# Deformable attention with experts on one core: front with eight TensorE taps and piece work between the rounds, last stage in eight pieces over two queues

### What does this kernel compute?

```python
q = _gconv1x1(xn, qw)
off = conv_general_dilated(qg, off_dw_w, (4, 4), ((1, 1), (1, 1)), feature_group_count=DH)   # 6 x 6 taps
off = gelu(off + off_dw_b)
off = tanh(einsum('bchw,oc->bohw', off, off_pw_w)) * OFF_SCALE
...
kv = _grid_sample(xn.reshape(b * GROUPS, DH, H, W), vgrid_scaled)
k = _gconv1x1(kv, kw)
v = _gconv1x1(kv, vw)
...
pos = grid_q[:, :, None, :] - grid_kv[:, None, :, :]
bias = sign(pos) * log1p(abs(pos))
bias = relu(bias @ cpb_w1 + cpb_b1)
bias = relu(bias @ cpb_w2 + cpb_b2)
bias = (bias @ cpb_w3 + cpb_b3)
sim = einsum('bhid,bhjd->bhij', qh, kh) + bias
attn = softmax(sim, axis=-1)
...
```

### What does the change do?

TensorE takes eight taps instead of six, and VectorE spreads its 28 over three accumulators. The log offsets are computed two rounds earlier, with an early activation of `Ln`, and the pieces are computed between the rounds. SyncE waits for the pieces alone, and the loads of `yp` move into the loop's block. ScalarE copies the sampled values ahead of the table activation. The last stage goes in eight pieces of 256 tokens; SyncE and ScalarE issue the reads in turn, every piece has its own place in `o_cm` and its own bank of PSUM.

```diff
 Q_PHASE = HQ // DS + 1
-PE_TAPS = 6
+PE_TAPS = 8
 ACT_HATS = (1, 4, 6)
...
         diag_w = lay(PE_TAPS, P)
-        acc = lay(2, G * JG, JW)
+        acc = lay(3, G * JG, JW)
         off = lay(G, JG, JW)
...
                 load_offsets(sp, 0, 0)
-                sp.wait_ge(kv_ready, 4)
+                sp.wait_ge(kv_ready, 2)
                 for r, (_, piece) in enumerate(PIECES):
...
                 sp.wait_ge(edges_clear, 1)
-                for b in range(NB):
-                    load_pieces(sp, b, b)
...
-                pe.wait_ge(kv_ready, 2)
+                pe.wait_ge(kv_ready, 3)
                 pe.wait_ge(th_ready, 2 * NB * NI)
...
                 last.then_inc(kv_done, 1)
-                pe.wait_ge(kv_ready, 3)
+                pe.wait_ge(kv_ready, 4)
                 pe.wait_ge(act_kept, JS + 3)
...
                     if kt == U_AFTER:
+                        nc.scalar.activation(warm_f, ident[:, 0:1], ACT.Ln, bias=1.0)
                         act.wait_ge(pos_ready, 1)
...
                         nc.scalar.activation(mag, mag, ACT.Ln, bias=1.0).then_inc(mag_ready, 1)
-
-                act.wait_ge(u_ready, 1)
-                nc.scalar.activation(u16(0), pos.rearrange("p u w -> p (u w)"), ACT.Copy).then_inc(act_kept, 1)
-                act.wait_ge(kv_ready, 1)
-                nc.scalar.activation(u16(1), u_rest, ACT.Copy).then_inc(act_kept, 1)
+                    if kt == U_AFTER + 2:
+                        act.wait_ge(u_ready, 1)
+                        nc.scalar.activation(u16(0), pos.rearrange("p u w -> p (u w)"), ACT.Copy).then_inc(act_kept, 1)
+                    if kt == U_AFTER + 4:
+                        act.wait_ge(kv_ready, 1)
+                        nc.scalar.activation(u16(1), u_rest, ACT.Copy).then_inc(act_kept, 1)
+
+                act.wait_ge(kv_ready, 3)
+                nc.scalar.activation(twice(1), kv.rearrange("p c (g u) -> p c g u", g=JG), ACT.Copy).then_inc(act_kept, 1)
                 act.wait_ge(u_loaded[0], 16 * 2 * JS)
                 nc.scalar.activation(tab[0][1], tab[0][1], ACT.Identity, scale=negs[:, 0:1], bias=negs[:, 1:2])
-                act.wait_ge(kv_ready, 2)
-                nc.scalar.activation(twice(1), kv.rearrange("p c (g u) -> p c g u", g=JG), ACT.Copy).then_inc(act_kept, 1)
                 act.wait_ge(kv_done, 2)
...
                         dve.wait_ge(edge_kept, NB * NI)
-                    if n < 2:
+                    if n < 3:
                         nc.vector.tensor_scalar(acc[:, n], tap(k), w, None, ALU.mult).then_inc(tap_done, 1)
                     else:
-                        dve.wait_ge(tap_done, n - 1)
-                        nc.vector.scalar_tensor_tensor(acc[:, n % 2], tap(k), w, acc[:, n % 2], ALU.mult, ALU.add
+                        dve.wait_ge(tap_done, n - 2)
+                        nc.vector.scalar_tensor_tensor(acc[:, n % 3], tap(k), w, acc[:, n % 3], ALU.mult, ALU.add
                                                        ).then_inc(tap_done, 1)
...
                 link(nc.vector.tensor_tensor(acc[:, 0], acc[:, 0], acc[:, 1], ALU.add))
+                link(nc.vector.tensor_tensor(acc[:, 0], acc[:, 0], acc[:, 2], ALU.add))
                 dve.wait_ge(conv_done, 1)
...
                         nc.vector.tensor_tensor(hat[:, kt % 2], wx, d, ALU.mult).then_inc(hat_ready, 1)
-                    if kt == U_AFTER - 1:
+                    if kt == U_AFTER - 2:
                         dve.wait_ge(pix_in, 16)
...
                                                        ALU.mult, ALU.add).then_inc(pos_ready, 1)
-                    if kt == U_AFTER + 1:
+                    if kt == U_AFTER - 1:
                         dve.wait_ge(mag_ready, 1)
                         nc.vector.tensor_tensor(pos, mag, sgn, ALU.mult).then_inc(u_ready, 1)
-
-                dve.wait_ge(act_kept, JS + 1)
-                nc.vector.tensor_tensor(u_rest, pos.rearrange("p u w -> p (u w)"), u16(0), ALU.subtract
-                                        ).then_inc(kv_ready, 1)
+                    if kt == U_AFTER + 2:
+                        dve.wait_ge(act_kept, JS + 1)
+                        nc.vector.tensor_tensor(u_rest, pos.rearrange("p u w -> p (u w)"), u16(0), ALU.subtract
+                                                ).then_inc(kv_ready, 1)
+                    if kt == U_AFTER + 4:
+                        dve.wait_ge(act_kept, JS + 2)
+                        nc.vector.tensor_tensor(u16(2), u_rest, u16(1), ALU.subtract).then_inc(kv_ready, 1)
+
                 dve.wait_ge(samp_done, KT)
...
                 nc.vector.tensor_copy(twice(0), sampled).then_inc(kv_ready, 1)
-                dve.wait_ge(act_kept, JS + 2)
-                nc.vector.tensor_tensor(u16(2), u_rest, u16(1), ALU.subtract).then_inc(kv_ready, 1)
                 dve.wait_ge(kv_done, 1)
...
+                for b in range(NB):
+                    load_pieces(sp, b, b)
                 for dst, n in ((out_wt[:], "out_wt"), (mlp1_t, "mlp1_t"), (mlp2_t, "mlp2_t")):
...
         yg = lay(NT, C)
-        o_cm = lay(CT, 2, IB)
+        o_cm = lay(CT, TOK)
         assert lay.at <= xf_at
...
                 esem(n) for n in "dve_e e_turned e_kept y_done y_kept rest_loaded f_ready f_turned f_kept".split())
-            stored = [esem(f"stored{i}") for i in range(2)]
+            stored = esem("stored")
             loaded = [esem(f"loaded{i}") for i in range(IN_RING // 2)]
             sent = [esem(f"sent{i}") for i in range(OUT_RING)]
+            z_in = loaded + [esem(f"z_in{i}") for i in range(len(loaded), NT // 2)]
             block = moe.enter_context(nc.Block())
...
                 return JOBS.index(("full", e))
+
+            def z_rows(i):
+
+                return z_dram[2 * i * P:(2 * i + 2) * P].rearrange("(t p) c -> p t c", p=P)
...
                     sp.wait_ge(sent[i], 16 * ((NJ - 1 - i) // OUT_RING + 1))
-                for n in range(NBK):
-                    sp.dma_start(yg[:, n * TB:(n + 1) * TB],
-                                 z_dram[n * IB:(n + 1) * IB].rearrange("(t p) c -> p t c", p=P)).then_inc(loaded[n], 16)
-                for n in range(NBK):
-                    b, h = divmod(n, NI)
-                    sp.wait_ge(f_kept, n + 1)
-                    sp.dma_start(out[b].rearrange("(c p) n -> p c n", p=P)[:, :, h * IB:(h + 1) * IB],
-                                 o_cm[:, :, n % 2]).then_inc(stored[n % 2], 16)
-                for i in range(2):
-                    sp.wait_ge(stored[i], 16 * (NBK // 2))
+                for i in range(0, NT // 2, 2):
+                    sp.dma_start(yg[:, 2 * i:2 * i + 2], z_rows(i)).then_inc(z_in[i], 16)
+                for i in range(NT // 2):
+                    b, r = divmod(2 * i * P, HW)
+                    sp.wait_ge(f_kept, i + 1)
+                    sp.dma_start(out[b].rearrange("(c p) n -> p c n", p=P)[:, :, r:r + 2 * P],
+                                 o_cm[:, :, 2 * i * P:(2 * i + 2) * P]).then_inc(stored, 16)
+                sp.wait_ge(stored, 16 * (NT // 2))
...
                                          ACT.Copy).then_inc(e_kept, 1)
-                for n in range(NBK):
-                    act.wait_ge(f_turned, n + 1)
-                    if n >= 2:
-                        act.wait_ge(stored[n % 2], 16 * (n // 2))
-                    nc.scalar.activation(o_cm[:, :, n % 2], ps[:, 4 + 2 * (n % 2):6 + 2 * (n % 2), :],
-                                         ACT.Copy).then_inc(f_kept, 1)
+                for i in range(OUT_RING):
+                    act.wait_ge(sent[i], 16 * ((NJ - 1 - i) // OUT_RING + 1))
+                for i in range(1, NT // 2, 2):
+                    act.dma_start(yg[:, 2 * i:2 * i + 2], z_rows(i)).then_inc(z_in[i], 16)
+                for i in range(NT // 2):
+                    act.wait_ge(f_turned, i + 1)
+                    nc.scalar.activation(o_cm[:, :, 2 * i * P:(2 * i + 2) * P],
+                                         ps[:, i, :].rearrange("p (c n) -> p c n", c=CT), ACT.Copy).then_inc(f_kept, 1)
...
                 pe.wait_ge(y_kept, NJ)
-                for n in range(NBK):
-                    if n >= 2:
-                        pe.wait_ge(f_kept, n - 1)
-                    pe.wait_ge(f_ready, TB * (n + 1))
-                    for ct in range(CT):
-                        for t in range(TB):
-                            last = pe.transpose(ps[:, 4 + 2 * (n % 2) + ct, t * P:(t + 1) * P],
-                                                yg[:, n * TB + t, ct * P:(ct + 1) * P], ident)
+                for i in range(NT // 2):
+                    for t in range(2):
+                        pe.wait_ge(f_ready, 2 * i + t + 1)
+                        for ct in range(CT):
+                            last = pe.transpose(ps[:, i, (ct * 2 + t) * P:(ct * 2 + t + 1) * P],
+                                                yg[:, 2 * i + t, ct * P:(ct + 1) * P], ident)
                     last.then_inc(f_turned, 1)
...
```

(2 more changed lines are left out.)

### What did one profiled run look like?

One profiled execution on the slowest core, in us unless ns is written; L12 is line 12 of the kernel. 1 busy time (PEld: TensorE's weight loads), 2 busy tenths in 40 slices (PEclk: granted clock), 3 DMA queues, 4 the chain that ended last, 5 costly groups with the idle time before them and its releaser, 6 DMA issues. The chain is left out here.

```text
span 1219.9 us, 24276 instructions
## 1 busy us (share of the span) xinstructions
PE 1101.7 (90%) x9912; PEld 479.7 (39%) x9912; DVE 1022.1 (84%) x1324; ACT 936.6 (77%) x1120; POOL 133.9 (11%) x102
## 2 busy tenths in 40 slices
PE   5359999999999999999999999999899978988563
PEld 3212222332332323323233233232488866766343
DVE  7779999999999999999999999999455558888443
ACT  3659999999999999999999999999745533554321
POOL 0010110101101101011011010100000021022152
PEclk9579999999999999999999999999899999999677
DMA  3161010110101101101011010500000010002044
GB/s 111 45 231 30 6 36 1 36 35 2 36 1 36 36 2 36 35 2 36 2 35 36 1 36 15 174 2 1 1 1 1 1 69 1 2 19 101 16 124 159
DMA packets 25516, 47.29 MB, mean 39 GB/s; under 512 B 5188, under 2 KB 13073, under 8 KB 24511
## 3 DMA queue, kind: packets, MB, share of 16 engines
q1 hardware_dynamic: 23680, 42.50, 11.7%
q0 software_dynamic: 1728, 3.25, 0.8%
HBM read 35.12 MB, written 12.10 MB: 39 GB/s over the span
## 5 line engine op out<-in xcount | busy, mean ns | idle before, releaser
L878 DVE SCALAR_TENSOR_TENSOR front_arena<-t_tm,cols_sb 128x1024 f32<-128x1024 f32 x512 | 641.4, 1297 | 9.6 <-PEq L806 9.1
L824 PE MATMUL ps<-front_arena,pbw_sb 64*64 64x512 f32 x4096 | 483.8, 601 | 14.2 <-DVE front_arena L887 10.4
L920 ACT ACTIVATE front_arena<-ps,cols_sb 128x1024 f32<-128x1024 f32 x384 | 421.3, 1121 | 38.8 <-PE ps L824 38.8
L824 PEld LDWEIGHTS ps<-front_arena,pbw_sb 64*64 64x64 f32 x4096 | 135.8, 132 | 355.9 <-ACT front_arena L920 222.3
L844 PE MATMUL ps<-front_arena,pbw_sb 128*32 128x512 f32 x2048 | 246.1, 598 | 0.0
L908 ACT ACTIVATE front_arena<-front_arena 128x1024 f32<-128x1024 f32 x224 | 237.8, 1062 | 8.8 <-DVE front_arena L878 8.8
L920 ACT ACTIVATE front_arena<-ps,pb_merged 128x1024 f32<-128x1024 f32 x128 | 145.0, 1133 | 0.0
L790 POOL TENSOR_SCALAR t_tm<-t_tm,negs 128x1024 f32<-128x1024 f32 x15 | 69.1, 4610 | 629.2 <-DMA t_tm<-log_offsets 629.1
L887 DVE TENSOR_SCALAR front_arena<-front_arena 128x1024 f32<-128x1024 f32 x160 | 109.1, 682 | 0.0
L844 PEld LDWEIGHTS ps<-front_arena,pbw_sb 128*32 128x32 f32 x2048 | 53.4, 109 | 128.6 <-issue 78.6
L831 PE MATMUL ps<-yp,alpha 64*64 64x512 bf16 x512 | 50.7, 376 | 0.0
(11 more groups left out here) (257 smaller groups left out, 1211.7 us busy)
## 6 DMA issues: line engine op xcount, KB each, us to landing
t_tm<-log_offsets SPq DMA_DIRECT2D x64, 256.0 KB, 4.7
expert_in<-front_arena SPq DMA_DIRECT2D x4, 514.0 KB
tail_arena<-expert_in SPq DMA_DIRECT2D x16, 128.5 KB, 2.2
x_cm<-in_x_cm SPq DMA_DIRECT2D x2, 1024.0 KB, 6.2
mlp_w_sb<-in_mlp_t SPq DMA_DIRECT2D x2, 1024.0 KB, 7.5
ew_a_sb<-in_ew_t SPq DMA_DIRECT2D x1, 2048.0 KB, 13.1
token_out<-front_arena SPq DMA_DIRECT2D x4, 512.0 KB
mlp_w_sb<-in_ew_t SPq DMA_DIRECT2D x1, 2048.0 KB, 7.3
```

The source lines that it names most:

```text
L824: last = pe.matmul(ps[i * HID:(i + 1) * HID, bank(s) + j, :], w2[r], h1[r, i * IB:(i + 1) * IB], start=True, stop=not merged(s))
L878: nc.vector.scalar_tensor_tensor(z1[:, s % Z_RING], tab[b][0][:, f, :].unsqueeze(1).to_broadcast([P, W, W]), cols[:, C_W1:C_W1 + 1], tab[b ...
L920: nc.scalar.activation(h2[:, s % H2_RING].rearrange("p j n -> p (j n)"), ps[:, bank(s):bank(s) + 2, :].rearrange("p a n -> p (a n)"), ACT. ...
```

### How fast was the old version?

| | before |
|---|---|
| median of three runs | 1223.95 us (1221.34 to 1226.43) |
| the profiled execution | 1221.66 us, span 1219.9 us |
| TensorE busy | 1101.7 us (90%) |
| VectorE busy | 1022.1 us (84%) |
| ScalarE busy | 936.6 us (77%) |
| start of the loop's first VectorE instruction (line 878) | 71.53 us |
| first read of `token_out` issued (line 1858) | 1202.25 us |

### Faster or slower?

The edit saved 0.76% of the run time.

The changed kernel takes 1215.23 us (median of seven runs, 1213.57 to 1217.30), the kernel before 1226.04 us in the same series (1221.34 to 1227.91). The ratio is 0.9924 with a 95% interval of 0.9909 to 0.9938; of 1224 us that is 9.3 us less (7.6 to 11.1). The two medians lie 10.8 us apart, but the seven runs of the kernel before spread over 6.6 us, so the interval is the safer figure.

A forecast was written before the change was run, and what follows sets the result against it. The prediction took the start of the loop plus the length of the last stage as the bound, leaving the loop alone. About 6 us from the front and 3.5 to 4 from the end made 10 us: 1214 us, range 1208 to 1219.

The forecast's parts named there:

- SyncE is the last to leave the front, and then ScalarE sets the start: Front: piece loads hold SyncE to 70.42 us; issued after the block, SyncE ends near 63 to 64, 3.8 us gained.
- the order of the copy and the table activation: Front, ScalarE: the copy no longer stands behind a table activation that waited for a transfer; 2.5 us gained.
- the logarithm inside the rounds: Front: logarithm and piece arithmetic move into the rounds, VectorE waiting some 1.8 us for the logarithm; about 1 us lost.
- Two taps fewer on VectorE: Front: 0.58 us per tap, with one accumulator more to add and one tap as plain multiply; 0.9 us gained.
- a third accumulator: Front, VectorE: not counted on to speed up the taps themselves; if it did, up to 4 us more.
- The extra taps on TensorE: Front: the taps added on TensorE are hidden; no time was counted for them.
- Front: Everything ahead of the long loop: the loop was to start earlier by about 6 us in sum.
- Last stage: End of kernel: last eviction ends near 1213 us instead of 1216.6; 3.5 to 4 us gained, all on the path.
- the first piece: Last stage: with eight pieces, the first one read lands perhaps 1 us earlier.
- The wait for a store: Last stage: the last eviction started only at 1215.62 us, waiting for a store to free its half; room for all ends this.
- The way to a slower end: Loop: first merged step waits over 10 us for late piece loads, giving 1227 us; chance of slower 0.03.

### Why was the prediction right?

Forecast were 1214 us in a range of 1208 to 1219, 10 us less than before. Measured were 1215.23 us and 9.3 us less (7.6 to 11.1). The main cause is that the loop over 512 steps starts 7.1 us earlier, at 64.47 us instead of 71.53; with the new front alone the kernel took 7.7 us less (ratio 0.9937, 0.9920 to 0.9954). The second is a last stage of 14.7 us instead of 17.65; alone it gave 2.8 us (ratio 0.9977, 0.9964 to 0.9990).

- *SyncE is the last to leave the front, and then ScalarE sets the start: 3.8 us.* Right. SyncE issued the loads of the pieces until 70.42 us, ScalarE was done at 66.59. With only those loads moved into the loop's block, the loop started at 67.99 and the kernel took 3.9 us less (2.4 to 5.5). That made SyncE (67.17) and ScalarE (66.97) nearly equal, so the rest of the gain needed both to end earlier.
- *ScalarE gets 2.5 us from the order of the copy and the table activation, less 1 us for the logarithm inside the rounds.* Right for the first: the copy now follows its input by 0.45 us instead of 2.92, 2.5 us less. The second was over-sized: VectorE did wait 1.92 us for the logarithm (1.8 forecast), but from the storage of the points to the end of the rounds it took only 0.5 us more (21.75 instead of 21.22). Its idle time there did not grow (5.6 us instead of 5.7), as it waits less for ScalarE elsewhere; it was busy for 0.6 us more, one subtraction of the pieces that used to come behind the rounds.
- *Two taps fewer on VectorE: 0.9 us, and nothing from a third accumulator.* The point storage was issued at 37.47 us instead of 38.24: 0.8 us. A tap starts 0.59 us after the one ahead of it with three accumulators (11.77 us for 20) and 0.58 with two; its mean length went from 675 to 693 ns. The dependence between taps was not what set their pace. The extra taps on TensorE were hidden, as forecast: VectorE adds TensorE's sum without a wait.
- *Front about 6 us.* Measured 7.1. The last of the two to end moved by 6.4 us (70.42 to 64.04), near the sum of 6.2; the other 0.7 is that the loop follows 0.43 us behind ScalarE, where it had followed 1.11 us behind SyncE's last issue.
- *Last stage 3.5 to 4 us.* Mis-sized: 3.0. The last eviction ended 3.2 us earlier, counted from the first read. Of this the first piece gave 0.5 us, not 1, with 256 KB pieces on two queues, and VectorE's sixteen steps took 0.15 us longer. Then 0.2 us went back behind the last eviction (3.48 us instead of 3.26). The wait for a store did end: with room for all four old pieces and nothing else, the last eviction ended 1.6 us earlier, but the stage was 1.0 us shorter, since the last stores then crowd (3.85 us behind the last eviction instead of 3.26). The smaller pieces, each with its own PSUM bank, and the second queue gave the other 2.0; with all reads on SyncE's queue the stage took 15.5 us, so the queue is 0.8 of it. These shares come from one trace each and are too small for the timed runs.
- *The way to a slower end: the loop's first merged step waits over 10 us for the late piece loads, behind offset tables and weights.* It did not come: the first matmul that reads them started 9.5 us into the loop, where it had started at 9.1, and no trace shows a wait for them. The premise was wrong in part: they are issued from 64.31 us, ahead of the weights (67.51 us).

The Trainium skill, "DMA: Bandwidth & Descriptors", section "Issuing engines are not separate DMA queues", says that starting transfers on several engines saves only the issuing sequencer's time. The traces agree: eight reads were issued in 3.96 us on one engine and in 2.0 us on two, and the gain was 0.8 us.

One thing the prediction did not have: the two profiled executions differ by 5.5 us, not by 10. Behind the loop TensorE's granted clock was 0.72 instead of 0.93 for the same 134 matmuls, which were busy for 22.05 us instead of 17.21, and the stretch took 30.4 us instead of 25.9. Three traces with the new front had 0.72, 0.72 and 0.88 there, over 30.4, 30.4 and 27.3 us; five with the old front had 0.87 to 0.93, over 25.9 to 26.4 us. From its first VectorE instruction the loop took the same time in all eight (811.2 to 811.4 us to a mark just behind it), so the earlier start was not lost in the loop but behind it, in some traces. With the old front, too, the whole way from the loop's start to the first read differed by 3.2 us between traces. The profiled execution of before (1221.66 us) was among the quickest of its kernel, whose runs went to 1227.91. The timed runs show the gain of both ends; whether the new front regularly loses one or two microseconds to the clock was not settled.

### What carries over to other kernels?

Where stages are divided by a point that all engines must pass, compare the ends of all queues there, the one that only issues transfers included: what the next stage needs late can be issued behind the point, and the gain stops at the second-last engine. In a final stage follow the chain from the last read to the last store; finer pieces with room of their own shorten the end by what no longer waits, minus the crowding of the last stores. When a pair of traces contradicts the timed runs, compare them stage by stage, and look at the clock of unchanged work before blaming the change.

### What did the runs show of the hardware?

- The same work reaches the last stage at different times. In four traces of kernels with equal work ahead of it, the first read was issued at 1201.89, 1202.25, 1203.66 and 1204.96 us. In 19 runs of the kernel before, the four longest (1225.78 to 1227.72 us) had a mean granted clock of 0.946 to 0.948, the others 0.948 to 0.955. In the 5 us that begin 10 us ahead of the last addition of the MLP the clock was 1.00 in the two early ones, 0.70 and 0.66 in the two late ones. The Trainium skill, "TensorE: Matmul & The Clock Gate", Part 1, says that the gate follows how busy TensorE has lately been and is not reset when a kernel starts, so that one kernel sees it switch at other places from run to run. These spreads agree with that.
- A tap on VectorE, 128x256 f32 with a strided input, starts 0.58 us after the one ahead of it; the contiguous scaling steps of the last stage, of the same size and operation, start 0.40 us apart (6.42 us for 16). What of this is the stride was not tested.
- SyncE needs 0.5 to 0.8 us to issue one transfer (3.96 us for 8 reads of `token_out`, 3.15 us for 4 small ones of `yp`), which is how a queue without arithmetic held up the loop.
